# A message-passing and mixture-of-experts layer: the last four tiles become a thirteenth dense set

### What is the reference?

```python
x = x + gnn(layernorm(x), W, bias, src, dst, edge_weight)   # segment_sum of (h[dst] * weight) by src, plus bias
xn = layernorm(x) * gamma + beta
logits = xn @ Wr + br
top_vals, top_idx = top_k(logits, 2)
w_full = scatter(softmax(top_vals), top_idx)                # 12500 x 8, two entries a row are not zero
y = 0
for e in range(8):                                          # 256 -> 512 -> 256
    h = gelu(xn @ W1[e] + b1[e])
    y = y + (h @ W2[e] + b2[e]) * w_full[:, e]
out = x + y
```

### What was edited?

The list of where dense sets begin gets a thirteenth entry, tile 94, so tiles 94 to 97 are dense and no longer routed. 46 tiles remain routed, in parts of 30 and 16, and so in 38 and 24 blocks. A set's experts still come in one step each from four steps behind its begin in a count of eight a set: those of the thirteenth have numbers 96 to 103, and the loops of the engines now run to that number. The numbers 0 to 95 keep their steps. Everything that was worked out from `t // (2 * SB)` goes through the dictionary `set_of`.

```diff
--- before.py
+++ after.py
@@ -96,10 +96,12 @@
     assert (LROWS + RU * P) * KPER <= edge_list.shape[0] and NU % RL == 0
 
     SB = 4
-    NSET = NT // (2 * SB)
+    begins = list(range(0, NT - 2 * SB + 1, 2 * SB)) + [NT - SB]
+    NSET = len(begins)
+    set_of = {b + q: (c, q) for c, b in enumerate(begins) for q in range(SB)}
     NEX = NSET * NE
     NHC = NE * KH
-    routed = [t for t in range(NT) if t % (2 * SB) >= SB or t >= 2 * SB * NSET]
+    routed = [t for t in range(NT) if t not in set_of]
     place_of = {t: j for j, t in enumerate(routed)}
     NR = len(routed)
     R0 = 2 * NR // 3
@@ -876,8 +878,8 @@
             def transposed(t):
                 act.wait_ge(s_tr, t + 1)
                 reached(act, s_lgm, t - 1)
-                q, c = t % (2 * SB), t // (2 * SB)
-                dense = t not in place_of
+                dense = t in set_of
+                c, q = set_of.get(t, (0, 0))
                 if dense:
                     reached(act, s_xTl, c * SB + q - 1)
                 for k in range(KD):
@@ -918,7 +920,7 @@
                     act.dma_start(out[0:P - PAD, :], acc[PAD:P, 0, 0, :]).then_inc(s_ost, 16)
                     r, q = P - PAD, 1
                 else:
-                    r, q = c * 2 * SB * P - PAD, 0
+                    r, q = begins[c] * P - PAD, 0
                 act.dma_start(out[r:r + (SB - q) * P, :].rearrange("(q p) d -> p q d", p=P),
                               acc[:, c % 2, q:SB, :]).then_inc(s_ost, 16)
 
@@ -931,7 +933,7 @@
 
             act.wait_ge(s_constv, 1)
             act.dma_start(xt[0][PAD:P, :], x[0:P - PAD, :]).then_inc(s_xl[0], 16)
-            for t in range(NT + SB - 1):
+            for t in range(NEX + SB):
                 i = t - SB
                 if t + 1 < NT:
                     load_x(t + 1)
@@ -945,8 +947,8 @@
                     gelus(i)
                 if t < NT:
                     transposed(t)
-                    if t % (2 * SB) == SB - 1 and t // (2 * SB) < NSET:
-                        exps(t // (2 * SB))
+                    if t in set_of and set_of[t][1] == SB - 1:
+                        exps(set_of[t][0])
             store_set(NSET - 1)
             act.wait_ge(s_diffr, NR)
             nc.scalar.activation(ex_r[:, :], diff_r[:, :], ACT.Exp).then_inc(s_expr, 1)
@@ -1365,14 +1367,14 @@
                 normalise(zb[t % 2][:, :], rows, s_own3, OWN3 * t + 1, twice=True).then_inc(s_z, 1)
 
             def x_low(t):
-                q, c = t % (2 * SB), t // (2 * SB)
+                c, q = set_of[t]
                 dve.wait_ge(s_xTh, t + 1)
                 nc.vector.tensor_tensor(xTl[:, c % 2, :, q * P:(q + 1) * P], xT[t % 2][:, :, :],
                                         xTh[:, c % 2, :, q * P:(q + 1) * P], ALU.subtract).then_inc(s_xTl, 1)
 
             def top2(t):
-                dense = t not in place_of
-                q = t % (2 * SB)
+                dense = t in set_of
+                c, q = set_of.get(t, (0, 0))
                 biggest, which = (mx[:, q, :], ix[:, q, :]) if dense else (mxr[:, :], ixr[:, :])
                 dve.wait_ge(s_lgm, t + 1)
                 nc.vector.tensor_copy(lg[:, :], psM[:, 0:NE]).then_inc(s_lgc, 1)
@@ -1526,9 +1528,9 @@
                     top2(t)
                     if t in place_of:
                         choose(t)
-                    elif t % (2 * SB) == SB - 1:
-                        differences(t // (2 * SB))
-                        finalise(t // (2 * SB))
+                    elif set_of[t][1] == SB - 1:
+                        differences(set_of[t][0])
+                        finalise(set_of[t][0])
 
             dve.wait_ge(s_small, 16 * NSMALL)
             dve.wait_ge(s_bias, 1)
@@ -1543,7 +1545,7 @@
             nc.vector.memset(xTh[:, 0, :, :].rearrange("p k n -> p (k n)"), 0.0)
             nc.vector.memset(xTl[:, 0, :, :].rearrange("p k n -> p (k n)"), 0.0).then_inc(s_clear, 1)
             ahead(0)
-            for t in range(NT + SB + 1):
+            for t in range(NEX + SB + 1):
                 step(t)
 
             nc.vector.memset(zero_b, 0.0)
@@ -1777,7 +1779,7 @@
                     last.then_inc(s_y, 1)
 
             def weights_T(c):
-                t = c * 2 * SB + SB
+                t = begins[c] + SB
                 pe.wait_ge(s_wf, c + 1)
                 pe.wait_ge(s_xTh, t)
                 pe.wait_ge(s_lgc, t)
```

### What does the profiler show before the change?

How to read it: one execution, slowest core, us unless ns; L and a number is a source line. 1 busy time by engine, 2 the same in 40 slices (tenths; PEclk the granted TensorE clock), 3 DMA queues, 4 the chain that set the end, 5 groups by cost and what they waited for, 6 DMA issues and landing times.

```text
span 4047.2 us, 74660 instructions
## 1 busy us (share of the span) xinstructions
PE 3080.1 (76%) x20376; PEld 2068.7 (51%) x20376; DVE 2538.3 (63%) x6473; ACT 1084.7 (27%) x2341; POOL 2636.6 (65%) x2487
## 2 busy tenths in 40 slices
PE   7677434322698989989899898888998989099973
PEld 4445334321355555555555555555555556088762
DVE  8699658532466666666666666666666665145553
ACT  1353110000122222222222223222222222066542
POOL 1241778887777777777777777777777776620354
PEclk9899766655799999999999999999999999599987
DMA  5331110002344443434344434334344346552453
GB/s 156 108 110 58 36 29 13 7 10 59 111 114 116 116 117 110 117 112 117 110 114 113 115 111 118 113 110 113 112 112 120 109 116 102 174 165 86 131 179 113
DMA packets 288422, 420.11 MB, mean 104 GB/s; under 512 B 89734, under 2 KB 218315, under 8 KB 288139
## 3 DMA queue, kind: packets, MB, share of 16 engines
q0 software_dynamic: 109280, 279.33, 25.1%
q1 hardware_dynamic: 112536, 72.81, 6.4%
q10 hardware_dynamic: 66324, 64.42, 4.9%
HBM read 339.36 MB, written 76.98 MB: 103 GB/s over the span
## 4 chain that ended last, share of the span: by engine, by line
PE 35%; DVE 16%; issue 10%; POOL 6%; DVEq 5%; DMA 4%; SPq 1%; ACTq 0%; ACT 0%; POOLq 0%
PE bank L1775 13%; PE bank L1705 6%; PE bank L1758 4%; POOL area L749 4%; DVE area L1296 3%; PE bank L1707 3%; PE bank L1843 3%; PE bank L1860 2%; DVEq L1311 2%; DVE area L1304 2%; POOL zs L766 1%; DMA out_dram<-area 1%; DVE rel L1293 1%; DVEq L1304 1%; DVE rq L1341 1%
## 5 line engine op out<-in xcount | busy, mean ns | idle before, releaser
L749 POOL DMA_INDIRECT area<-h_table,listed x1856 | 1862.6, 1004 | 612.3 <-issue 545.6
L1705 PE MATMUL bank<-area 128*128 x2608 | 881.0, 386 | 75.4 <-issue 38.0
L1707 PE MATMUL bank<-area 128*128 x2608 | 718.8, 276 | 0.0
L899 ACT ACTIVATE area<-bank,b_t 128x512 f32<-128x512 f32 x384 | 263.8, 687 | 1454.1 <-PE bank L1758 902.5
L1775 PE MATMUL bank<-w2h,area 128*128 128x256 f16 x3072 | 591.3, 295 | 0.0
L1304 DVE TENSOR_TENSOR area<-area,listed 128x1024 f16 x652 | 423.0, 690 | 107.6 <-DVE area L1296 91.1
L1705 PEld LDWEIGHTS bank<-area 128*128 x2608 | 257.1, 99 | 412.4 <-issue 181.9
L717 POOL DMA_INDIRECT edge_list<-area,didx x256 | 414.8, 1620 | 77.2 <-issue 77.2
L1758 PE MATMUL bank<-area,w1h 128*128 128x512 f16 x1536 | 458.8, 381 | 0.0
L1775 PE MATMUL bank<-w2l,area 128*128 128x256 f16 x1536 | 453.8, 295 | 0.0
L1429 DVE SCALAR_TENSOR_TENSOR area<-bank,wfull,area 128x256 f32<-128x256 f32 x384 | 168.3, 480 | 302.1 <-PE bank L1775 302.1
(11 more groups left out here) (289 smaller groups left out, 4977.6 us busy)
## 6 DMA issues: line engine op xcount, KB each, us to landing
area<-h_table,listed POOLq DMA_INDIRECT x1856
area<-in_x_dram SPq DMA_DIRECT2D x194, 128.0 KB, 2.2
area<-zs SPq DMA_DIRECT2D x66, 256.0 KB, 2.8
ys<-area ACTq DMA_DIRECT2D x66, 256.0 KB
out_dram<-area ACTq DMA_DIRECT2D x100, 128.0 KB, 2.7
h_table<-area SPq DMA_DIRECT2D x97, 128.0 KB, 1.7
xt<-in_x_dram ACTq DMA_DIRECT2D x97, 128.0 KB
area<-in_L_ffn_W_dram ACTq DMA_DIRECT2D x16, 512.0 KB, 3.9
```

Source lines behind the costliest of these rows:

```text
L749: pool.indirect_dma_start(out=stage[:, (k % RU) * UNIT + 2 * D * c:(k % RU) * UNIT + 2 * D * (c + 1)], out_offset=None, in_=h_table[:, :], ...
L899: nc.scalar.activation(h32[:, m, :], psH[m][:, :], ACT.Gelu, scale=1.0 / WSCALE, bias=b1_t[:, e * KH + m:e * KH + m + 1])
L1705: nc.tensor.matmul(psA[:, :], target[:, ds(at, P, 2)], stage[:, ds(rows, 2 * D)], start=False, stop=False)
L1707: last = nc.tensor.matmul(psA[:, 0:D], target[:, ds(at + TGT // 2, P, 2)], stage[:, ds(rows, D)], start=False, stop=False)
```

### What were the times without the change?

| | before |
|---|---|
| runs, us | 4030.87, 4042.66, 4053.49 |
| median, us | 4042.66 |
| the profiled execution: own time, us | 4048.99 |
| its span, us | 4047.2 |
| mean granted TensorE clock | 0.886 of full |
| TensorE matmuls busy | 3080.1 us (76%) |
| VectorE busy | 2538.3 us (63%) |
| GpSimd busy | 2636.6 us (65%) |
| ScalarE busy | 1084.7 us (27%) |

### What was expected?

Experts fill TensorE's idle stretch between gathers and blocks, but late zeros delay the first block load: 17 us later, plus 2 for tables, minus 31.6 of block-stage work, about 12 us less: 4030 us, between 4013 and 4047.

### Faster or slower?

The kernel now needs 0.56% less time.

The changed kernel takes 4021.44 us (median of 15 runs, 4013.63 to 4031.93); the kernel before, run with it, took 4044.44 us (15 runs, 4030.87 to 4053.49). The ratio is 0.9944, with a 95% interval of 0.9933 to 0.9955: 0.56% less, 18 to 27 us.

What follows compares the result with a forecast made beforehand.

Steps and rivals of the forecast that it cites:

- The experts fall into the hole: Between gathers and blocks, TensorE idle from 3440.8 to about 3529 us: eight added experts, 85 us, run there beside GpSimd's scatters.
- The hole is not wholly free, because VectorE's zeros come behind the last expert: Before the blocks: clearing stores need zeros written behind the last expert, so they can begin only near 3530 us.
- The first load comes 17 us later: Start of the block stage: first block load near 3543 us instead of 3526.4, 17 us later than before.
- The tables of the last routed tile cost 2 us in step 94: Gather stage: these tables move from step 98 into step 94 and delay the stage by perhaps 2 us.
- The block stage loses 31.6 us: Behind the first load: three blocks 18.5 us, combining 12.7 less 3 given back, tail 3.4; together 31.6 us less.
- The way to slower: Outside the gathers: unhidden evictions, 16.7 us an expert instead of 10.6, blocks 49 us later, 4080 us; slower by over 0.5%: 0.08.

### Why the time fell, and where the prediction was right and wrong

The main cause: four tiles fewer to route take more off the kernel than their experts put on it, because the experts run almost wholly inside a stretch in which TensorE had nothing to do. With the four tiles out of the routing and their experts left out, the kernel took 4001.24 us, 42.8 less than the kernel before; with the experts, 84 us more of TensorE, it took 4021.44, so they cost 20.2 us. The traces show the same. From the first block load to the end the changed kernel needs 489.3 us against 520.8, which is 31.5 less. The first block load comes 12.2 us later behind the end of the gathers (139.2 us against 127.0), and that is a net figure: without the experts it comes at 117.7, so fewer scatters and row loads gain 9.3 us and the experts lose 21.5. The sum is -19.3 us behind the gathers in the two traces; the medians of 15 runs each say -23 us, with an interval of 18 to 27.

- **"The experts fall into the hole" held.** TensorE was busy for 80.5 of the 80.9 us from the b2 terms of the thirteenth set to the end of its last expert, and 84 us of added matmuls cost 20 us. The scatters beside them kept their pace (36 in 45 us with and without the experts).
- **"The hole is not wholly free, because VectorE's zeros come behind the last expert" held, and is shown.** SyncE waited 21.9 us for the memset. With the zeros written right behind the gathers the kernel took 4008.78 us, 12.7 less; the same move in the kernel before, where the queue came to the clearing later than the zeros, changed nothing (ratio 0.9993, 0.9982 to 1.0004). So of the experts' 20 us the zeros are 12.7.
- **"The first load comes 17 us later" was too much: it is 12.2.** The mis-sized term is the end of the last expert. Counted from the end of the gathers, it was put at 128.6 us (3528 less 3399.4) and came at 123.5. Of these 5.1 us, 3.5 lie ahead of the added experts. The prediction took the old end of the last expert of the twelfth set as a fixed base, but that base held a wait of 1.7 us for the rank matmuls of tile 97, which only a routed tile has, and about 1.5 us of matmuls at half speed behind the wait (0.63 us for a matmul that else takes 0.38). The first belongs to the change. The second was luck of that one execution: the kernel before with early zeros waited the same 1.7 us and ran the matmuls at 0.38. The other 1.6 us are the size of an expert: eight follow each other at 10.4 us and not at 10.6, which had the run-out of the last matmul in it. Further, the first clearing store left 3.7 us behind the last expert and not 2, and the clearing and the load took 12.0 us and not 13.2.
- **"The tables of the last routed tile cost 2 us in step 94" (the step of the tile loop into which they move) was wrong: they cost nothing that shows.** The tile closed behind them took 31.7 us against 31.6.
- **"The block stage loses 31.6 us" held in the sum, in part by luck.** From the transposes of block 0: 41 blocks instead of 44 took 19.5 us less (18.5 forecast), the stretch with combines and the blocks behind it 9.4 less (9.7), the rest from the last block on 2.6 less (3.4). But that stretch took 170.1 us in the kernel before and 173.5 in its copy with early zeros, whose block stage has the same instructions. Against the copy the block stage is 35.6 us shorter. The 8.5 us for a block beside combines was also a little high: 934 matmuls are 17.3 blocks and not 17, so 8.4 us.
- **The way to slower, unhidden evictions at 16.7 us an expert, did not come.** The loop issues the first layer of one expert and then the second layer of the one before it. So the evictions of the first have other matmuls beside them in the hole too, without any gather: the experts follow each other at 10.4 us with TensorE never idle between them.

So direction and range were right, but the forecast of 12 us was about half of the measured change. The measured 0.56% (0.45 to 0.67) lies, if narrowly, in "faster by over 0.5%", which had been given a chance of 0.3, and not in "within 0.5%", given 0.62. Of the gap of 11 us, 6.8 us are the two terms above (4.8 of the later load and 2 of the tables). The rest, about 4 us, is of the size by which single executions differ: against the trace of the copy with early zeros the change is worth -22.2 us behind the gathers and not -19.3. Which of the two stands nearer to the median is not shown.

The -7.8 us by which the profiled execution of the changed kernel ended its gathers sooner must not be booked to the change: the kernel before with the early zeros, which has the same instructions up to there as the kernel before, ended them 11.1 us sooner than that one's profiled execution. A small effect of the change on the gather stage, of a few us either way, stays open.

The clock shows a side effect of the filled hole. In the kernel before the granted clock from 3455 to 3500 us was 0.50 of full, the lower level of 1.2 GHz, after TensorE had run dry; with the experts it is 1.00, 2.4 GHz. The Trainium skill, page "TensorE: Matmul & The Clock Gate", Part 1, has it that the clock's default state is throttled and activity releases it; by that rule both levels are as expected, and the trace agrees. The block stage gains nothing from it here, since both kernels run dry once more before the first block. The four transposes of block 0 take 1.09 us in both, against 0.60 in the changed kernel with early zeros, where they follow the last expert at once; and a matmul of its first layer takes 0.42 us in all three, against 0.27 some blocks later:

```profile
3529.33 1.09 PE L1827 MATMUL bank<-ident,area 128*128 128x128 f32 x4 [88.59 <-DMA area<-zs]
3533.20 0.42 PE L1843 MATMUL bank<-area,w1l 128*128 128x256 f16 x1
...
3541.93 0.38 PE L1843 MATMUL bank<-area,w1h 128*128 128x256 f16 x2
3542.15 0.27 PE L1843 MATMUL bank<-area,w1l 128*128 128x256 f16 x1
```

### What carries over to other kernels?

An engine's idle stretch is worth filling even with more total work, if what it waits for goes on beside it and the new work takes something off a stage that the same engine bounds: here 84 us more in the hole cost 20 us of time, and the routed work that they replace had cost 43. Before filling it, look for small preparations that the program puts behind the filled-in loop, as the zeros were: they cost nothing while the loop ends early, and cost 12.7 us once it ends late. And when two profiled executions are compared, cut them at a point ahead of which nothing was changed, and don't credit the change with what lies before.

### What did the runs show of the hardware that was not expected?

The same instructions took 3399.4 us to the end of the gathers in one execution (the kernel before) and 3388.3 in another (the kernel before with early zeros, which differs only behind that point). A part of it can be seen at single tiles: one took 24.3 or 22.4 us, with the mean granted clock over 100 us at 0.95 or 0.98. From 1000 us to the end of the gathers the time at the lower clock was 249 us in the slowest of the five traces and 221 to 237 us in the others, but among those four it does not order the ends (237 us in the one that ended first), so the clock is at most a part of it. Behind a wait of 1.7 us of TensorE, in the same place of both kernels, the next matmuls ran at half speed in one execution and at full speed in the other. The fifteen executions of the kernel before spread over 22.6 us, 0.56%, as much as the whole effect of the change: a difference of that size between two single executions of this kernel says nothing.
